# Grouping the value products of an attention stage two units at a visit

## What was changed

The products of units 0 to 7 are issued in four visits of two units; units 8 to 11 stay where they were. A step's number beyond 37 means the next group. The number of probability buffers (`PROBS = 4`) and of banks is the same.

```diff
-PRODUCTS_AT = (5, 7, 10, 14, 18, 23, 27, 31, 37, 37, 37, 40)
+PRODUCTS_AT = (9, 9, 14, 14, 23, 23, 31, 31, 37, 37, 37, 40)
```

## The program it belongs to

```python
attn = jnp.einsum('bhqd,bhkd->bhqk', q, k) * scale + alibi
attn = jnp.where(causal, attn, jnp.finfo(x.dtype).min)
p = jax.nn.softmax(attn, axis=-1)
out = jnp.einsum('bhqk,bhkd->bhqd', p, v)        # the value products
...
x = x + out @ Wo + bo + moe(xn)
```

## Baseline

| what | value |
|---|---|
| median of 3 runs | 737.63 us (736.5 to 743.31) |
| profiled execution, its own time | 738.57 us |
| span in the profile | 736.7 us |
| TensorE busy | 689.6 us (94%) |
| VectorE busy | 567.0 us (77%) |
| ScalarE busy | 423.9 us (58%) |
| value products, first to last start | 75.2 to 515.9 us |
| value products (L1407) | 1536 matmuls, 159.2 us busy |
| exponentials (L862) | 608, 306.7 us busy |

### Profiler output for the unedited kernel

How to read it: one execution, slowest core, us unless ns; L and a number is a source line. 1 busy time by engine, 2 the same in 40 slices (tenths; PEclk the granted TensorE clock), 3 DMA queues, 4 the chain that set the end, 5 groups by cost and what they waited for, 6 DMA issues and landing times.

```text
span 736.7 us, 17549 instructions
## 1 busy us (share of the span) xinstructions
PE 689.6 (94%) x5560; PEld 428.0 (58%) x5561; DVE 567.0 (77%) x1773; ACT 423.9 (58%) x877; POOL 313.2 (43%) x446
## 2 busy tenths in 40 slices
PE   7889999999999999999999999999899999999970
PEld 5655343343344444444444444346899999999970
DVE  6866999989989989969989989961466666666635
ACT  4274766777767877757877777756323333333320
POOL 2160553644335654645654564551223333333330
PEclk9698999999999999989999999999999999999995
DMA  9770545435555343364343354321522222222219
GB/s 214 172 187 2 119 111 122 147 103 117 160 135 154 111 139 104 91 165 110 109 141 100 100 120 125 105 78 31 115 40 48 49 50 49 52 47 54 47 34 342
DMA packets 115108, 79.14 MB, mean 107 GB/s; under 512 B 59696, under 2 KB 99120, under 8 KB 114912
## 3 DMA queue, kind: packets, MB, share of 16 engines
q1 hardware_dynamic: 108368, 65.00, 36.0%
q0 software_dynamic: 4608, 9.71, 4.1%
q10 hardware_dynamic: 2064, 3.58, 1.6%
HBM read 45.00 MB, written 32.84 MB: 106 GB/s over the span
## 4 chain that ended last, share of the span: by engine, by line
PE 73%; DMA 7%; DVE 6%; POOL 5%; SPq 3%; issue 3%; ACT 3%; POOLq 0%; DVEq 0%; ACTq 0%
PE ps L1496 16%; PE ps L1407 15%; PE ps L1360 15%; PE ps L1389 13%; PE ps L1506 8%; POOL prob_sb L716 2%; DVE junk L1132 2%; PE ps L1297 2%; DVE mx L1137 2%; PE ps L1419 2%; DMA xn_all<-routed 2%; PE ps L1282 1%; DMA bo_row<-in_L_attn_bo 1%; ACT prob_sb L862 1%; POOL slots L696 1%
## 5 line engine op out<-in xcount | busy, mean ns | idle before, releaser
L862 ACT ACTIVATE prob_sb<-ps 128x512 f32<-128x512 f32 (+1 forms) x608 | 306.7, 576 | 123.5 <-PE ps L1389 97.7
L1132 DVE CUSTOM_DVE_ANT_0 junk<-ps,causal_sb 128x256 bf16<-128x256 f32 (+3 forms) x512 | 220.0, 486 | 38.0 <-PE ps L1360 35.7
L1360 PE MATMUL ps<-ks,qs 75*128 75x512 bf16 (+3 forms) x768 | 226.2, 331 | 5.2 <-ACT vall L802 1.9
L1389 PE MATMUL ps<-qs,ks 103*128 103x128 bf16 (+4 forms) x1152 | 225.6, 275 | 2.2 <-DMA qs<-mt 1.6
L716 POOL TENSOR_SCALAR_AFFINE_SELECT prob_sb<-prob_sb 128x512 f32<-128x512 f32 x128 | 83.8, 667 | 192.7 <-ACT prob_sb L862 192.2
L1137 DVE TENSOR_REDUCE mx<-ps 128x1 f32<-128x512 f32 x256 | 157.9, 679 | 9.6 <-PE ps L1360 7.1
L1407 PE MATMUL ps<-prob_sb,vs 128*32 128x512 f32 (+3 forms) x1536 | 159.2, 502 | 1.8 <-POOL prob_sb L716 1.7
L1360 PEld LDWEIGHTS ps<-ks,qs 75*128 75x128 bf16 x768 | 70.5, 98 | 134.9 <-DVE mx L1137 50.0
L1496 PE MATMUL ps<-row_out_all,qs 128*128 128x128 f32 x1136 | 138.6, 275 | 2.7 <-DVE qs L1162 2.7
L1389 PEld LDWEIGHTS ps<-qs,ks 78*128 78x128 bf16 (+1 forms) x1152 | 102.6, 99 | 64.1 <-ACT prob_sb L862 8.9
L1496 PEld LDWEIGHTS ps<-row_out_all,qs 128*128 128x128 f32 x1136 | 132.5, 192 | 3.3 <-DVE qs L1162 3.0
(11 more groups left out here) (144 smaller groups left out, 428.0 us busy)
## 6 DMA issues: line engine op xcount, KB each, us to landing
qs<-q_split SPq DMA_DIRECT2D x96, 96.0 KB
ks<-k_split SPq DMA_DIRECT2D x96, 96.0 KB
results<-ot SPq DMA_DIRECT2D x32, 256.0 KB, 2.4
slots<-padrow SPq DMA_DIRECT2D x9, 520.0 KB, 7.6
row_x<-slots SPq DMA_DIRECT2D x144, 32.0 KB
q_split<-attn SPq DMA_DIRECT2D x10, 256.0 KB, 4.0
attn<-results SPq DMA_DIRECT2D x4, 512.0 KB, 5.1
weights<-in_L_ffn_Wg SPq DMA_DIRECT2D x8, 256.0 KB
```

The costliest lines, as they stand in the source:

```text
L862: nc.scalar.activation(prob[u % PROBS][:, h:h + heads, 0:n], ps[:, score_bank(g, j), 0:heads * n].rearrange("p (c t) -> p c t", c=heads), ...
L1132: ins = nc.vector.tensor_tensor_reduce(out=junk[bank][:, k * n:(k + 1) * n], in0=src, in1=causal_sb[:, HALF - n:HALF], scale=1.0, scalar=N ...
L1360: last = nc.tensor.matmul(ps[:, bank_of("chunk", g, i), k * n:(k + 1) * n], qs[g % 2][0:ROW_MAX, qt // QT, h + k, (qt % QT) * P:(qt % QT + ...
L1389: last = nc.tensor.matmul(ps[:, score_bank(g, j), k * n + lo - q0:k * n + hi - q0], ks[g % 2][0:rows, kt // QT, h + k, (kt % QT) * P:(kt % ...
```

## Timing with the edit

The kernel now needs 4.8% more time.

The changed kernel took 774.23 us (773.57 to 775.27, median of four runs) against 740.47 us for four runs of the kernel before: a ratio of the means of 1.0476, 95% interval 1.041 to 1.0542. It is slower by some 34 us. One run of the kernel before (751.82 us) and two of the kernel with the first pair at step 7 (758.71 and 760.99 us, at granted clocks of 0.936 and 0.938) were slow, over 1.5% above the fastest of the same kernel, and are left out of ratios and comparisons. The profiled execution took 773.57 us, its span is 771.8 us.

What follows compares the result with a forecast made beforehand. TensorE was taken to bound the attention stage, with little margin. Eleven groups netting 11 x (0.88 - 0.7) = 2 us, plus some of the saved 0.88 in the others, made 4 to 5 us: 733 us, range 724 to 740.

Steps and rivals of the forecast that it cites:

- TensorE bounds the stage, VectorE stands level in the first five groups: Attention stage: TensorE busy 60.00 us of 60 late, 56.18 against VectorE's 55.98 early; gains hardly count in the first five groups.
- A visit costs 0.22 us beside its columns; 64 saved visits are 14 us at most: Switches between score and product matmuls: 0.22 us per visit, four visits saved in 16 groups, ceiling 14 us.
- In the run of nine steps without a visit (15 to 23) the last score waits 0.7 us for ScalarE: Fills 15 to 23: ScalarE's exponentials and output copies delay the last score 0.7 us per group, 11 us in 16 groups.
- the way to the other side: Long runs without a visit: VectorE's four banks fill, TensorE waits 1.3 us per group instead of 0.7, time 744 us.
- The double visit of units 0 and 1 at step 9 costs TensorE nothing: Behind fill 9: fill 11's exponential is held until unit 0 is done, about 1 us on ScalarE, not felt by TensorE.

## Review

### Why the prediction was wrong

The forecast was 733 us with a range of 724 to 740, with a chance of 0.14 for slower by over 1%; the kernel took 774.23 us, 34 us more than before.

**The main cause** is a wait that the two moved products had covered. At step 8 of each group TensorE issues score fill 11, which needs row maxima that go from a transpose at step 1 through ScalarE, GpSimd and three DMAs: 4.63 us. Before, TensorE reached fill 11 5.07 us after the transpose, of which the product visits of units 0 and 1 at steps 5 and 7 made 1.95 us. Moved to step 9, they left 3.1 us, and TensorE's waits for these DMAs rose from 1.6 us in total to 22.8. With this pair alone moved, the kernel took 762.81 us against 741.51, 21 us more. With all four pairs kept but the first put at step 7, the wait fell to 2.6 us and the two of its four runs that are compared took 743.80 and 747.65 us. With the pair left at step 9 and the chain started earlier, the wait fell to 10.5 us and the time to 759.99 us.

**The second cause** is the pair of units 4 and 5. With unit 4 alone moved from step 18 to 23 the kernel took 755.9 us against 741.79, 14 us more. Steps 15 to 22 then have no product visit between them; VectorE sets their pace (0.57 us a step behind the transpose in the second group, against 0.44 that TensorE needs). In four of the first five groups, where VectorE also chooses experts for the tokens, the granted clock fell behind the run. The first pair alone (+21 us) and the three later pairs alone (753.84 us, +12 us) add up to 33 us, close to the measured 34; each of the two has some 5 us of uncertainty either way.

**The clock.** About half of the loss is the lower clock, not the idle time: of the 35.1 us by which the span grew, 17.2 are longer busy time of TensorE for the same matmuls, and groups at full clock grew by 1.05 us, 17 us if all 16 had. In the changed kernel's trace seven of the eleven stretches in which the attention ran at half clock begin within 1 us of the end of a wait of fill 11. Filling the wait with matmuls of no use, which left groups at full clock at 27.5 us, brought the time down by 12.7 us and the granted clock from 0.934 to 0.938 up to 0.957 to 0.966. The idle gaps of TensorE ahead of such falls were short: one of 1.24 us behind gaps of 0.15 us in the run of steps 15 to 23 (three later pairs alone), waits of 0.87 to 2.70 us at fill 11 (the changed kernel). The Trainium skill, page "TensorE: Matmul & The Clock Gate", section "A second HAM failure mode: psum-queue depth-cycling", says that micro-idle gaps between groups of matmuls can make the clock swing between its two levels. The trace agrees: matmuls of 512 columns stood 0.43 us apart behind such gaps, 0.22 otherwise. Why one group falls and the next, with the same waits, does not, stays open.

Point by point:

- *TensorE bounds the stage, VectorE stands level in the first five groups.* Held before the change. But it was used only to shrink the gain; that the clock can fall in these groups, as it did in four of the five with unit 4 alone moved, was left out.
- *A visit costs 0.22 us beside its columns; 64 saved visits are 14 us at most.* The price held: from the score ahead to the chunk behind, less that score's own 0.22 us, a visit of one unit took 1.09 us (308.07 to 309.38 us before) and one of two units 1.95 us (307.75 to 309.92 after), so a merge saves 0.23 us. It did not reach the time: with the three later pairs alone, groups at full clock took 26.57 to 26.87 us where they had taken 26.29 to 26.58. The Trainium skill, page "TensorEngine Tiling (Array Packing)", section "Key Properties", says that a change of tiling mode drains TensorE. The price of the visit fits that; no run separates a drain from other costs.
- *In the run of nine steps without a visit (15 to 23) the last score waits 0.7 us for ScalarE.* The size came out by luck, the engine was wrong: with the three later pairs alone a group at full clock lost about 0.7 us in this run (an estimate: 5.63 us from the visit ahead of the run to the one behind it, 345.78 to 351.41 us, against 4.93 at 0.22 us a matmul), on chunks that waited for VectorE's reads of the four chunk banks. Those waits were priced as the way to the other side, at 744 us.
- *The double visit of units 0 and 1 at step 9 costs TensorE nothing.* **This is the step that failed.** It asked only which buffer the moved products release, and held that ScalarE's stall is not felt. It did not ask which wait the products had stood in front of: fill 11 now waited 1.4 us for the row maxima in a group at full clock, and 22.8 us in all. In the kernel before, the profile's page showed the edge: score matmuls waited 1.6 us in total for that DMA, in three waits, and in a full-clock group without such a wait the chain of 4.63 us had only 0.44 us to spare.

### What to carry to other kernels

On an engine that takes its work in order, as TensorE took its matmuls here, every piece of work is also cover for the waits behind it. Before moving one back, list each wait between its old and its new place, and compare the time from that wait's source with the work that is left in front. A small total wait on the page, as 1.6 us here, can be the tip of a chain with no slack; and product visits, which wait for nothing of VectorE, did better here spread out than in pairs, as the argument goes because each gives VectorE time to catch up with its chunks.

### What was not expected of the hardware

The clock fell behind waits of 0.9 to 2.7 us at fill 11 in the changed kernel. In the kernel with the three later pairs alone, TensorE waited 1.24 us for VectorE at 117.39 us, and all matmuls from 117.90 to 121.71 us were issued at half the rate. Not every such wait was followed by a fall: waits of 1.38 us in the groups from 298 to 436 us of the changed kernel were not. Matmuls of no use, put into this wait, gave 12.7 us back without bringing score fill 11 forward.
